# Expert layer of a two-layer decoder: the rows of a group are transposed one group ahead

**Profile.** The page is one execution under the profiler, slowest core; times in us unless marked ns, Lnnn a source line. Parts: engine busy times, 40 slices in busy tenths (PEclk is TensorE's granted clock), DMA queues, the critical chain, the costliest instruction groups (busy, mean ns, idle before and its releaser), DMA issues. The chain is left out here.

```text
span 3329.9 us, 98459 instructions
## 1 busy us (share of the span) xinstructions
PE 3005.2 (90%) x27585; PEld 2224.3 (67%) x27741; DVE 2416.3 (73%) x8136; ACT 2245.5 (67%) x8822; POOL 1387.4 (42%) x2572
## 2 busy tenths in 40 slices
PE   7999998999999999999999995887996999957776
PEld 4555555788888888888888873665774666634444
DVE  6888887677777777777777772115666999968886
ACT  6888887666666666666666662235775999955554
POOL 5777775122222222222222210005664777737765
PEclk9999999999999999999999997998997999979999
DMA  5000000100000000000000001220000000000000
GB/s 150 0 0 0 0 0 15 66 5 6 5 5 3 5 5 4 5 5 5 5 4 4 5 3 46 79 81 24 17 17 5 6 6 7 6 3 7 13 19 13
DMA packets 80372, 54.45 MB, mean 16 GB/s; under 512 B 24801, under 2 KB 74413, under 8 KB 80160
## 3 DMA queue, kind: packets, MB, share of 16 engines
q1 hardware_dynamic: 76192, 45.26, 4.8%
q0 software_dynamic: 4096, 8.16, 0.8%
HBM read 32.66 MB, written 20.97 MB: 16 GB/s over the span
## 5 line engine op out<-in xcount | busy, mean ns | idle before, releaser
L884 DVE COPY b_prT<-b_tr 128x512 f32<-128x512 f32 x512 | 352.0, 688 | 237.8 <-PE b_tr L776 233.4
L1142 ACT ACTIVATE b_pr<-b_sc,b_low 128x205 f32<-128x205 f32 x1024 | 430.3, 430 | 33.7 <-DVE b_low L860 33.7
L472 ACT ACTIVATE a_pr<-a_sc,a_low 128x128 f32<-128x128 f32 x1024 | 359.9, 386 | 12.9 <-DVE a_low L375 7.6
L875 DVE TENSOR_SCALAR b_pn<-b_pr,b_rec 128x205 f32<-128x205 f32 x1024 | 298.4, 334 | 54.9 <-DVE b_rec L869 0.3
L776 PE MATMUL b_tr<-all_ident,b_pn 128*128 128x128 f32 x2048 | 323.2, 281 | 5.3 <-DVE b_prT L884 3.1
L1199 POOL TENSOR_TENSOR b_ln_var<-b_ln_mean_var,all_eps 128x1 f32<-128x1 f32 x64 | 12.0, 187 | 756.3 <-DVE b_ln_mean_var L151 756.3
L2102 ACT ACTIVATE f_pr<-f_sc,f_low 128x77 f32<-128x77 f32 x1024 | 315.8, 332 | 13.9 <-DVE f_low L2010 13.4
L511 POOL TENSOR_TENSOR a_pn<-a_pr,a_rec 128x512 f32<-128x512 f32 x256 | 260.9, 1040 | 123.9 <-DVE a_rec L383 111.8
L776 PEld LDWEIGHTS b_tr<-all_ident,b_pn 128*128 128x128 f32 x2048 | 227.2, 141 | 86.8 <-issue 79.1
L860 DVE TENSOR_REDUCE b_low<-b_sc 128x4 f32<-128x820 f32 x256 | 256.3, 1001 | 9.3 <-PE b_sc L764 9.3
L764 PE MATMUL b_sc<-b_kT,b_q 64*128 64x205 f32 x2048 | 247.2, 359 | 0.0
(11 more groups left out here) (303 smaller groups left out, 8142.3 us busy)
## 6 DMA issues: line engine op xcount, KB each, us to landing
scratch_x<-b_zeros SPq DMA_DIRECT2D x12, 512.0 KB, 5.0
e_xr<-scratch_x SPq DMA_DIRECT2D x24, 256.0 KB, 3.0
scratch_y<-e_yr SPq DMA_DIRECT2D x24, 256.0 KB, 2.4
all_X<-in_x SPq DMA_DIRECT2D x8, 512.0 KB, 7.0
e_w<-in_e_w SPq DMA_DIRECT2D x16, 256.0 KB, 3.1
out_x<-all_X SPq DMA_DIRECT2D x8, 512.0 KB, 3.2
w_mask<-in_mask SPq DMA_DIRECT2D x1, 2464.0 KB, 10.6
b_cT<-in_ctxT SPq DMA_DIRECT2D x32, 77.0 KB, 2.0
```

Source lines behind the costliest of these rows:

```text
L472: op = act.activation(pr[:, g, u], sc[:, g, 128 * u:128 * u + 128], ACT.Exp, bias=low[:, g, u:u + 1], scale=-1.0, accum_out=sums[:, g, u:u ...
L875: op = dve.tensor_scalar(pn[:, j % 2, g, 0:KN], pr[:, j % 2, g, 0:KN], rec[:, j % 2, g:g + 1], None, ALU.mult)
L884: dve.tensor_copy(prT[:, j % 2, i].rearrange("p h t q -> p (h t q)"), tr[:]).then_inc(prT_made, 1)
L1142: op = act.activation(pr[:, j % 2, g, 0:KN], sc[:, j % 2, h, KN * i:KN * i + KN], ACT.Exp, bias=low[:, j % 2, g:g + 1], scale=-1.0, accum_ ...
```

**Timings so far.**

| | before |
|---|---|
| median of 3 runs | 3333.78 us (3331.46 to 3334.45) |
| the profiled execution, its own time | 3331.96 us |
| its span | 3329.9 us |
| mean granted TensorE clock | 0.976 of full speed |
| TensorE matmul busy | 3005.2 us, 90% |
| TensorE weight load busy | 2224.3 us, 67% |
| VectorE busy | 2416.3 us, 73% |
| ScalarE busy | 2245.5 us, 67% |
| GpSimd busy | 1387.4 us, 42% |
| expert stage, first transpose to the last bias add | 2041.98 to 2255.18 us of the span |

**Task.**

```python
def _L0_ffn_ref(x, router_w, w1, b1, w2, b2):   # x here: layernorm of the running X, (64, 128, 128)
    B, T, D = x.shape
    E = router_w.shape[0]                          # 8
    N = B * T                                      # 8192 tokens
    C = max(math.ceil(CAPACITY_FACTOR * N / E), 1) # 1536 rows for each expert
    x_flat = x.reshape(N, D)
    ...
    buf = jnp.zeros((E, C, D), dtype=x.dtype).at[chosen_e, pos_c].add(x_flat * kept[:, None].astype(x.dtype))
    h = jax.nn.gelu(jnp.einsum('ecd,edf->ecf', buf, w1) + b1[:, None, :], approximate=False)
    eo = jnp.einsum('ecf,efd->ecd', h, w2) + b2[:, None, :]
    y = eo[chosen_e, pos_c] * (chosen_p * kept.astype(x.dtype))[:, None]
    return y.reshape(B, T, D)

...
x = x + _L0_attn_ref(_layernorm(x, axis=-1), ...)
x = x + _L0_xattn_ref(_layernorm(x, axis=-1), ctx_1024, ...)
x = x + _L0_ffn_ref(_layernorm(x, axis=-1), L0_ffn_router_w, L0_ffn_w1, L0_ffn_b1, L0_ffn_w2, L0_ffn_b2)
x = x + _L1_attn_ref(_layernorm(x, axis=-1), ...)
x = x + _L1_xattn_ref(_layernorm(x, axis=-1), ...)
x = x + _L1_ffn_ref(_layernorm(x, axis=-1), ...)
return x
```

**Change tried.** TensorE's order around group n becomes: first products of n, transposes of n+1, second products of n-1. VectorE copies the transposed rows of group n+1 where it copied those of group n, so it adds the bias to group n-1 behind that copy. The transposes and the copy of group 0 stand ahead of the loop. The last pair of experts leaves the loop as a body of its own, so that no group behind the last one is transposed; SyncE's condition for leaving out the first two stores is made to fit that. The loads and stores, their order and what they wait for stay as they are.

```diff
--- before.py
+++ after.py
@@ -1310,8 +1310,9 @@
         def over_pairs(eng, body):
 
             body(0)
-            with eng.Fori(1, E // 2) as j:
+            with eng.Fori(1, E // 2 - 1) as j:
                 body(j)
+            body(E // 2 - 1)
 
         with nc.Block() as block:
             @block.sync
@@ -1334,7 +1335,7 @@
                             if due(n - 1):
                                 sp.wait_ge(xT_made, n - 1)
                             sp.dma_start(xr[:, k % 2], x_rows[n]).then_inc(x_loaded[k % 2], 16)
-                            if not (isinstance(j, int) and k < 2):
+                            if not (isinstance(j, int) and j == 0 and k < 2):
                                 store(n - 2, k % 2)
 
                 def store(n, ring):
@@ -1387,13 +1388,17 @@
                 def body(j):
 
                     for k in range(N):
-                        transposes(j, k)
                         up(j, k)
+                        if k < N - 1:
+                            transposes(j, k + 1)
+                        elif not (isinstance(j, int) and j == E // 2 - 1):
+                            transposes(j + 1, 0)
                         if k > 0:
                             down(j, k - 1)
                         elif not (isinstance(j, int) and j == 0):
                             down(j - 1, N - 1)
 
+                transposes(0, 0)
                 over_pairs(pe, body)
                 down(E // 2 - 1, N - 1)
 
@@ -1434,12 +1439,16 @@
 
                 def body(j):
                     for k in range(N):
-                        copy_xT(j, k)
+                        if k < N - 1:
+                            copy_xT(j, k + 1)
+                        elif not (isinstance(j, int) and j == E // 2 - 1):
+                            copy_xT(j + 1, 0)
                         if k > 0:
                             add_bias(j, k - 1)
                         elif not (isinstance(j, int) and j == 0):
                             add_bias(j - 1, N - 1)
 
+                copy_xT(0, 0)
                 over_pairs(dve, body)
                 add_bias(E // 2 - 1, N - 1)
```

**After the run.** Change in run time: +0.97%.

The changed kernel takes 3366.39 us (3364.79 to 3368.71), beside 3333.45 us for the kernel before on the same chip: a ratio of 1.0097, with a 95% interval of 1.0085 to 1.0110. It is slower by 32.9 us, or 1.0%. The profiled execution took 3366.67 us, its span is 3364.7 us.

The account below looks back on a forecast made before the run. TensorE was taken to bound the expert stage. Ordinary groups +14.8 us, expert starts +28.7 us and the copy wait -23.8 us gave +19.7 us, about 3354 us, with 3342 to 3367 us to hold it 8 times in 10.

Parts of the forecast that it names:

- The wait for the copy goes: TensorE, before each group's first products: its 23 waits for VectorE's copy of the transposed rows disappear, -23.8 us.
- The ordinary groups wait for the DMA as long as they had waited for the copy: TensorE, before the next transposes in 14 ordinary groups: 1.06 us of waiting for the rows each, +14.8 us.
- The weights in front of the load make an expert's start cost four times as much: 7 starts of an expert: the load goes behind four transfers, so TensorE waits 4.10 us each, +28.7 us.
- The clock: TensorE, in the longer gaps: a falling clock could add to the time; nothing for it in the sum.

**Why the prediction was right in direction and in the waits, and low by 12 us.**

The main cause of the result is the order of SyncE's one queue. The load of the next group's rows stands behind a store that waits for the bias add of an older group, and at an expert's start behind four weight transfers as well. The old order of TensorE left 8.79 us from group to group for this; the new one needs the rows right after the first products, 3.44 us from their start. TensorE therefore waits 21 times, 42.4 us in all, where it had waited 23.8 us for VectorE's copy. Another 13.8 us come from TensorE's clock, which falls to half at the seven longest of these waits. With the store moved one place back in the queue, and nothing else touched, the waits for the rows vanished and the changed kernel took 3306.23 us, 29 us less than the kernel before (3335.28 us, timed beside it) in place of 33 more. With the same edit of the store the kernel before, with its old order of TensorE, stayed where it was, at 3334.68 us.

Point by point, with each term of the sum as forecast and as measured. The waits are measured from the start of the first products to the start of the next transposes, less the 3.44 us that this takes without a wait. "Without waits" is here and below the changed kernel with the store moved one place back. The measured sum, 31.3 us, is to be set against the 31.5 us by which the stage grew.

| step | forecast, us | measured, us |
|---|---|---|
| TensorE no longer waits for the copy | -23.8 | -28.3 |
| 14 ordinary groups wait for the rows | +14.8 | +15.8 |
| 7 starts of an expert wait for the rows | +28.7 | +30.0 |
| second products at half clock behind the long waits | 0 | +13.8 |
| sum | +19.7 | +31.3 |

- **The wait for the copy goes.** Right, and mis-sized. The stage is 184.86 us long with the new order and no waits behind its start, against 213.20 before, so 28.3 us less. The forecast took only the idle time before the first products, 1.09 us a group; from one group's start to the next the period fell by 1.35 us, from 8.79 to 7.44.
- **The ordinary groups wait for the DMA as long as they had waited for the copy.** Right: 1.06 us was forecast for each, by setting the load's issue (1.59 us behind the second products) and its landing (3.0 us) against the first products (3.53 us). The measured mean is 1.13 us.
- **The weights in front of the load make an expert's start cost four times as much.** Right in size, but by two errors that cancel: 4.10 us was forecast for each and 4.28 us measured on average. The load was to be issued 4.63 us behind the start of the first products and to land 3.0 us later. It was issued after 3.82 us on average (in the kernel before the last of the four transfers had taken 1.14 us to issue at the place that was read, in the changed kernel it took 0.34 to 0.43 us), and the transposes began 3.90 us after the issue, since rows behind the weights landed later (with the load put ahead of the weights it was 2.99 us at one such start). That these two nearly made up for each other is luck. With the load issued ahead of the weights these waits fell to those of the other groups (0.93 us on average), and the kernel took 3330.12 us.
- **The clock.** This is the step that failed. The forecast named a falling clock as something that could add to the time, and put nothing for it into the sum. In the changed kernel the granted clock goes to 0.50, which is 1.2 of 2.4 GHz, in four of the seven long gaps and, at the other three, 0.1 to 0.8 us behind the gap's end; the second products behind them take 4.89 to 6.18 us in place of 3.74. From the transposes to the next first products these seven groups took 41.8 us, where seven take 28.1 at full clock (7 x 4.01, as in the kernel without waits): the difference is 13.8 us. The gaps of about 1 us left the clock at full. That it is the idling and not the transfers was shown by filling each of these gaps with 24 transposes that no one reads: the rows came no sooner, six of the seven groups of second products took 3.74 us again, and the kernel took 3354.53 us, 12 us less than the changed one (14 us by the ratios to the kernel before, 1.0056 and 1.0097).
- The predicted 3354 us and the measured 3366.39 us differ by 12.4 us. The missing clock term alone is 13.8 us; the waits came out 2.3 us longer, and the larger saving took 4.5 us back; that makes 11.6, and the last 0.8 us lie outside these terms. The measured time lies only 0.6 us inside the upper bound of the range, 3367 us. Without the 4.5 us that the forecast missed on the other side it would have been about 3371 us and outside, so that the range held is in part luck.

The Trainium skill, "TensorE: Matmul & The Clock Gate", section "HAM oscillation — how this bites in real kernels", tells of a kernel in which a wait for a DMA ahead of each tile puts the tile's matmuls at the lower clock, again and again. This case's trace agrees: 4.14 us of idling for the rows, and then a granted clock of 0.50 for much of the second products behind it, and likewise at the other six starts of an expert.

The Trainium skill, "DMA: Bandwidth & Descriptors", section "Anatomy of one DMA — SWDGE (gpsimd) path", says that DMA engines do not wait on semaphores and that every such wait is done by the issuing sequencer ahead of the dispatch. What the trace shows on SyncE's queue fits that: the load waits for no semaphore of its own that is late, and still goes out only 0.6 us behind the store (2114.47 and 2115.06 us) that waited for the bias add.

Two things were not settled. The last pair of experts as a body of its own was not tried alone; it is part of the kernel with the store moved back, which ran in 3306.23 us, so it can't be what made the change slow. Behind the expert stage the changed kernel's profiled execution is 2.7 us longer than the one before (1077.5 against 1074.7 us), though that code is the same; over the six kernels profiled this stretch lies between 1074.7 and 1077.9 us, and nothing here ties it to the change.

**What to carry to other kernels.**

When an engine's work is moved earlier, look up for each of its inputs when the transfer is issued, and what stands ahead of it in the queue: a load behind a store that waits is only as early as that store. Set issue plus landing against what is left between the release and the new use, ordinary rounds and exceptional ones (here the starts of experts) apart. Then ask of every gap that is left on TensorE whether the clock will survive it: here gaps of about 1 us did no harm, while gaps of 3.5 to 4.9 us cost another 2 us each behind them.

**What the runs showed that had not been expected.**

- Idle time understates what a wait costs on TensorE. Taking away a wait of 1.09 us shortened the period of a group by 1.35 us. The rest shows where pieces meet. In the kernel before, the first products started 1.69 us behind the transposes (0.60 us of transposes and 1.09 us of idling); in the new order without waits the second products start 0.44 us behind them, before the last transpose has ended, which is 1.25 us less. And from the first products to what follows it takes 3.44 us in place of 3.53.
- Work that no one reads made the kernel faster: 24 transposes of the identity (2.78 us) inside each of seven gaps saved 12 us (14 us by the ratios). With them in place a remaining idle time of 1.3 to 1.6 us left the clock at full six times, and 1.87 us once did not.
